# Attention score bias from the score banks' own matmuls, with tanh reading PSUM in half steps

## The diff under test

The distance bias becomes part of the score banks: a matmul over 32 rows (nine of them not zero: the slope in three bfloat16 parts times the tile distance, the same three times the key's position in its tile, and slope times query position in three parts times one) opens each bank, and the score matmul accumulates onto it. A step falls into two halves of two key tiles, which use two banks each; one tanh over 1024 columns reads the two banks straight from PSUM, and one exp over 1024 columns follows. The shifts on VectorE, their tables and the bias operand of tanh are gone. The next scores of a half wait for that half's tanh. There are four buffers of probabilities of half a step in place of two of a whole one. The causal mask is one multiply for each half, the division one reciprocal of 512 columns. To make room for the new tables, one pair of rotation tables takes the place of two, so chunk 2 is projected first and chunk 0 second, and each chunk's tables are loaded once the chunk before has been rotated.

```diff
-ORDER = (0, 2, 3, 4, 1, 5, 6, 7)
+ORDER = (2, 0, 3, 4, 1, 5, 6, 7)
...
-         + [("Q", 0, h) for h in range(16)] + chunk_items(2, "TKV") + chunk_items(3, "TKV")
-         + chunk_items(4, "TKV") + [("Q", 4, h) for h in range(16)]
+         + [("Q", 1, h) for h in range(H)] + chunk_items(2, "TKV") + chunk_items(3, "TKV")
+         + chunk_items(4, "TKV") + [("Q", 4, h) for h in range(H)]
...
+def diagonals(w):
+
+    return sum(1 for v in range(w + 1) if STEPS[v // 2][0] == STEPS[v // 2][2])
+
+
+def half_items(w):
+
+    items = step_items(w // 2)
+    cut = (len(items) + 1) // 2
+    return items[cut:] if w % 2 else items[:cut]
+
+
+def last_rotation(ci):
+
+    return ("Q", ci, H - 1) if ci in (1, 4) else ("K", ci, 3)
...
+def bf16_parts(v):
+
+    v = np.asarray(v, dtype=np.float32)
+    hi = v.astype(BF)
+    r = v - hi.astype(np.float32)
+    mid = r.astype(BF)
+    return [hi, mid, (r - mid.astype(np.float32)).astype(BF)]
...
-    abias = np.zeros((128, H * 8), dtype=np.float32)
-    for h in range(H):
-        for b in range(8):
-            abias[:, h * 8 + b] = np.float32(
-                np.float64(CS) * np.float64(SLOPES[h]) * (b * -512.0))
...
+    slope = np.array(SLOPES, dtype=np.float32)
+    biasq = np.zeros((4, 32, H, 128), dtype=BF)
+    for r, part in enumerate(bf16_parts(slope)):
+        biasq[:, r], biasq[:, 3 + r] = part[:, None], part[:, None]
+    for r, part in enumerate(bf16_parts(-slope[:, None] * p[None, :].astype(np.float32))):
+        biasq[:, 6 + r] = part
+    biasq = biasq.reshape(128, H * 128)
     in_maps = []
...
+        biask[:, 0:3] = (128 * near[:, None] - 512 * np.arange(8)[None, :]).astype(BF)[:, None, :, None]
+        biask[:, 3:6] = p.astype(BF)
+        biask[:, 6:9] = 1.0
+        biask = biask.reshape(128, 1024)
         in_maps.append(dict(
             x_all=xs, wq=wqt, wk=wkt, wv=wvt,
...
     at(o, "lnfm1", [128, DC * 512], BF16)
+    for i in (0, 1):
+        o = at(o, f"u{i}", [128, 1024], F32)
     for i in range(4):
-        o = at(o, f"u{i}", [128, 512], F32)
-    for i in (0, 1):
-        o = at(o, f"pr{i}", [128, 2048], BF16)
+        o = at(o, f"pr{i}", [128, 1024], BF16)
     o = at(o, "rt1", [128, 512], F32)
     o = at(o, "rt2", [128, 512], F32)
-    for n_ in ("cosa", "sina", "cosb", "sinb"):
+    for n_ in ("cos", "sin"):
         o = at(o, n_, [128, 512], F32)
+    o = at(o, "biasq_sb", [128, H * 128], BF16)
     assert o <= 169 * KB
...
-    o = at(o, "dist_sb", [128, 512], F32)
+    o = at(o, "biask_sb", [128, 1024], BF16)
     o = at(o, "causal_sb", [128, 512], BF16)
-    o = at(o, "abias_sb", [128, H * 8], F32)
     o = at(o, "dsb", [128, 512], F32)
     for i in (0, 1):
         o = at(o, f"bst{i}", [128, 24], F32)
...
-    return P.b["lnfm1" if ci == 1 else "lnfm0"]
-
-
-def probs(P, n, i):
-
-    return P.b[f"pr{n % 2}"][:].rearrange("p (h k q) -> p h k q", h=4, k=4)[:, :, i, :]
+    return P.b["lnfm1" if ci == 0 else "lnfm0"]
+
+
+def probs(P, w, i):
+
+    return P.b[f"pr{w % 4}"][:, i * 512:(i + 1) * 512]
...
-    def scores(n):
+    def scores(w):
+
+        n, half = divmod(w, 2)
         k, g, bq = STEPS[n]
-        if n:
-            e.wait_ge(s["stt"], 4 * n)
-        a = 4 if k >= 4 else 0
-        e.wait_ge(s["rope"], 4 * roped(("Q", a, 4 * g + 3)) + 4)
+        if w >= 2:
+            e.wait_ge(s["tanh"], w - 1)
+        else:
+            e.wait_ge(s["atab"], 48)
+        for j in range(2):
+            r = 32 * (2 * half + j)
+            e.matmul(pf(P, 2 * half + j), b["biask_sb"][r:r + 32, (k - bq) * 128:(k - bq + 1) * 128],
+                     b["biasq_sb"][r:r + 32, g * 512:(g + 1) * 512], start=True, stop=False)
+        e.wait_ge(s["rope"], 4 * roped(("Q", 4 if k >= 4 else 1, 4 * g + 3)) + 4)
         last = max(ORDER.index(st // 4) for st in quad(bq))
         e.wait_ge(s["rope"], 4 * roped(("K", last, g)) + 4)
-        for i, st in enumerate(quad(bq)):
-            m = e.matmul(pq[:, i * 512:(i + 1) * 512], key_tile(P, g, st), q_cols(P, k, g), start=True, stop=True)
+        for j in range(2):
+            m = e.matmul(pf(P, 2 * half + j), key_tile(P, g, quad(bq)[2 * half + j]), q_cols(P, k, g),
+                         start=False, stop=True)
         m.then_inc(s["qk"], 1)
 
-    def weighted(n):
+    def weighted(w):
+        n, half = divmod(w, 2)
         k, g, bq = STEPS[n]
         if bq == k:
-            e.wait_ge(s["mask"], 4 * diagonals(n))
+            e.wait_ge(s["mask"], diagonals(w))
         else:
-            e.wait_ge(s["expo"], 4 * n + 4)
-        if bq == 0 and n:
+            e.wait_ge(s["expo"], w + 1)
+        if bq == 0 and half == 0 and n:
             e.wait_ge(s["cevac"], 4 * k + g)
             e.wait_ge(s["dcopy"], 4 * k + g)
         last = max(ORDER.index(st // 4) for st in quad(bq))
         e.wait_ge(s["vevac"], valued(("V", last, 3)) + 1)
-        for i, st in enumerate(quad(bq)):
-            first, end = bq == 0 and i == 0, bq == k and i == 3
-            e.matmul(P.p4[:], value_tile(P, st)[:, g * 128:(g + 1) * 128], probs(P, n, i), start=first, stop=end)
-        for i in range(4):
-            first, end = bq == 0 and i == 0, bq == k and i == 3
-            m = e.matmul(P.p5[:], ones[:], probs(P, n, i), start=first, stop=end)
+        first, end = bq == 0 and half == 0, bq == k and half == 1
+        for j in range(2):
+            e.matmul(P.p4[:], value_tile(P, quad(bq)[2 * half + j])[:, g * 128:(g + 1) * 128], probs(P, w, j),
+                     start=first and j == 0, stop=end and j == 1)
+        for j in range(2):
+            m = e.matmul(P.p5[:], ones[:], probs(P, w, j), start=first and j == 0, stop=end and j == 1)
         m.then_inc(s["pv"], 1)
 
     for item in ITEMS[:NPRE]:
         project(item)
     scores(0)
-    for n in range(NSTEP):
-        if NFRONT <= n < NSTEP - 1:
-            scores(n + 1)
-        for item in step_items(n):
-            project(item)
-        if n < NFRONT:
-            scores(n + 1)
-        weighted(n)
+    scores(1)
+    for w in range(2 * NSTEP):
+        if w < 2 * NFRONT and w % 2 == 0:
+            for item in step_items(w // 2):
+                project(item)
+        if w + 2 < 2 * NSTEP:
+            scores(w + 2)
+        if w >= 2 * NFRONT:
+            for item in half_items(w):
+                project(item)
+        if w:
+            weighted(w - 1)
+    weighted(2 * NSTEP - 1)
...
-                e.wait_ge(s["proj"], ended(ITEMS[place(item) - 1]))
+                e.wait_ge(s["proj"], ended(item))
...
-        e.wait_ge(s["pv"], n + 1)
+        e.wait_ge(s["pv"], 2 * n + 2)
...
-    e.wait_ge(s["atab"], 48)
-
-    def expo(n, h):
-        e.wait_ge(s["tanh"], 4 * n + h + 1)
-        if n >= 2 and h == 0:
-            e.wait_ge(s["pv"], n - 1)
-        e.activation(out=b[f"pr{n % 2}"][:, h * 512:(h + 1) * 512], in_=b[f"u{h}"][:], func=AF.Exp, scale=SOFTCAP
-                     ).then_inc(s["expo"], 1)
-
-    for n in range(NSTEP):
-        k, g, bq = STEPS[n]
-        for h in range(4):
-            c = (4 * g + h) * 8 + k - bq
-            e.wait_ge(s["stt"], 4 * n + h + 1)
-            e.activation(out=b[f"u{h}"][:], in_=b[f"u{h}"][:], func=AF.Tanh, scale=CS, bias=b["abias_sb"][:, c:c + 1]
-                         ).then_inc(s["tanh"], 1)
-            if h:
-                expo(n, h - 1)
-            elif n > NFRONT:
-                expo(n - 1, 3)
-                for item in step_items(n - 1):
+
+    def expo(w):
+        e.wait_ge(s["tanh"], w + 1)
+        if w >= 4:
+            e.wait_ge(s["pv"], w - 3)
+        e.activation(out=b[f"pr{w % 4}"][:], in_=b[f"u{w % 2}"][:], func=AF.Exp, scale=SOFTCAP).then_inc(s["expo"], 1)
+
+    for w in range(2 * NSTEP):
+        n, half = divmod(w, 2)
+        e.wait_ge(s["qk"], w + 1)
+        if w >= 2:
+            e.wait_ge(s["expo"], w - 1)
+        e.activation(out=b[f"u{half}"][:], in_=P.pq[:, half * 1024:(half + 1) * 1024], func=AF.Tanh, scale=CS
+                     ).then_inc(s["tanh"], 1)
+        if w and not (w <= 2 * NFRONT and half == 0):
+            expo(w - 1)
+        if w < 2 * NFRONT:
+            if half:
+                expo(w)
+                for item in step_items(n):
                     project(item)
-        if n and bq == 0:
-            leave(n - 1)
-        if n <= NFRONT - 1 or n == NSTEP - 1:
-            expo(n, 3)
-            for item in step_items(n):
-                project(item)
+                if n:
+                    leave(n - 1)
+        else:
+            if half and STEPS[n][2] == 0:
+                leave(n - 1)
+            if w > 2 * NFRONT:
+                for item in half_items(w - 1):
+                    project(item)
+    expo(2 * NSTEP - 1)
     leave(NSTEP - 1)
...
-        cos, sin = (b["cosa"], b["sina"]) if c < 2 else (b["cosb"], b["sinb"])
+        cos, sin = b["cos"], b["sin"]
         ps = pf(P, 6 + first_bank(item) % 2)
         if kind == "K" and i == 0:
```

(91 more changed lines are left out.)

## What the kernel has to compute

```python
q = rope(split_heads(ln(x) @ Wq))        # 16 heads of 128
k = rope(split_heads(ln(x) @ Wk))        # 4 groups of 128, each used by 4 heads
v = split_heads(ln(x) @ Wv)
s = einsum('bhtd,bhsd->bhts', q, k)
s = (s - slope[h] * abs(t_pos - s_pos)) / sqrt(128)
s = 30.0 * tanh(s / 30.0)
s = where(causal, s, -inf)
ctx = softmax(s) @ v
x = x + ctx @ Wo + bo
wq = ternary_quant(W)                    # groups of 64, scale = mean(abs), values -1, 0, 1
x = x + rms_norm(silu(ln(x) @ gate.T) * (ln(x) @ up.T)) @ proj.T
```

## The kernel as it stood

| | before |
|---|---|
| measured time, median | 3074.02 us |
| time of the profiled execution | 3064.25 us |
| its span on the slowest core, core 4 | 3062.7 us |
| granted TensorE clock of that core, mean | 0.918 |
| busy: TensorE, VectorE, ScalarE | 2601.1, 1943.9, 1692.4 us |
| VectorE shifts with distance (L815) | 576, 375.8 us |
| tanh and exp (L648, L640) | 576 each, 410.7 and 353.9 us |
| score, value and row-sum matmuls (L469, L485, L488) | 576 each |
| tanhs (four to a step) from 0 to 420, to 600, to 800, to 1000 us, and after | 68, 81, 110, 116, 204 |

### Profiler output for the unedited kernel

The page is one execution under the profiler, slowest core; times in us unless marked ns, Lnnn a source line. Parts: engine busy times, 40 slices in busy tenths (PEclk is TensorE's granted clock), DMA queues, the critical chain, the costliest instruction groups (busy, mean ns, idle before and its releaser), DMA issues.

```text
span 3062.7 us, 36837 instructions; the slowest of 8 cores (3045.6 to 3062.7 us)
## 1 busy us (share of the span) xinstructions
PE 2601.1 (85%) x11392; PEld 1131.7 (37%) x11392; DVE 1943.9 (63%) x2762; ACT 1692.4 (55%) x1964; POOL 162.9 (5%) x324
## 2 busy tenths in 40 slices
PE   3876789767676566667989999999999999999999
PEld 2323334323232122223434444444444444444444
DVE  5466789875664444433576666666666666676775
ACT  1123565677877666654255655656566565444442
POOL 1000000000000000000000000000000000000000
PEclk8888899988887777778999999999999999999999
DMA  9342114110001000019724333333333334545552
GB/s 222 74 76 76 61 57 90 63 56 8 1 1 28 1 1 0 1 41 219 166 42 69 63 68 67 65 69 63 69 66 66 69 63 86 108 93 109 96 110 56
DMA packets 58462, 209.51 MB, mean 68 GB/s; under 512 B 6816, under 2 KB 7072, under 8 KB 54048
## 3 DMA queue, kind: packets, MB, share of 16 engines
q0 software_dynamic: 36720, 135.28, 26.3%
q1 hardware_dynamic: 21552, 71.88, 6.9%
HBM read 325.62 MB, written 16.78 MB: 112 GB/s over the span
## 4 chain that ended last, share of the span: by engine, by line
PE 74%; DVE 12%; issue 6%; DMA 5%; ACT 3%; DVEq 1%; POOL 0%; ACTq 0%; POOLq 0%; SPq 0%
PE pq L567 28%; PE pq L593 14%; PE pf4t L485 5%; PE pf5t L488 5%; PE pq L469 4%; DVE u L815 4%; PE pf4t L513 3%; PE pf5t L513 3%; PE pq L535 2%; DVE dsb L825 2%; DMA wob<-wo 2%; DMA xt<-x_all 2%; DVE bst L765 2%; PE pf6t L456 2%; PE pf7t L456 1%
## 5 line engine op out<-in xcount | busy, mean ns | idle before, releaser
L567 PE MATMUL pq<-ln2x,aw 128*128 128x512 bf16 x4096 | 921.9, 380 | 11.7 <-DVE ln2x L883 11.7
L815 DVE SCALAR_TENSOR_TENSOR u<-dist_sb,pq 128x512 f32<-128x512 f32 x576 | 375.8, 677 | 362.0 <-PE pq L469 331.5
L648 ACT ACTIVATE u<-u,abias_sb 128x512 f32<-128x512 f32 x576 | 410.7, 713 | 349.0 <-DVE u L815 349.0
L567 PEld LDWEIGHTS pq<-ln2x,aw 128*128 128x128 bf16 x4096 | 400.7, 98 | 501.7 <-issue 21.2
L671 ACT ACTIVATE aw<-raw 128x2048 bf16<-128x2048 bf16 x192 | 366.1, 1907 | 379.1 <-PE pq L593 227.5
L485 PE MATMUL pf4t<-pr,vtm 128*128 128x512 bf16 x576 | 207.1, 497 | 301.9 <-ACT pr L640 207.2
L593 PE MATMUL pq<-hn,aw 128*128 128x512 bf16 x2048 | 452.5, 379 | 0.0
L673 ACT ACTIVATE raw<-raw 128x2048 bf16<-128x2048 bf16 x192 | 366.8, 1910 | 18.4 <-ACT aw L671 1.1
L640 ACT ACTIVATE pr<-u 128x512 bf16<-128x512 f32 x576 | 353.9, 615 | 0.0
L593 PEld LDWEIGHTS pq<-hn,aw 128*128 128x128 bf16 x2048 | 200.1, 98 | 241.9
L754 DVE TENSOR_TENSOR aw<-aw,raw 128x2048 bf16<-128x2048 bf16 x192 | 235.3, 1226 | 34.2 <-DVE aw L750 34.2
(11 more groups left out here) (104 smaller groups left out, 2127.2 us busy)
## 6 DMA issues: line engine op xcount, KB each, us to landing
raw<-wt POOLq DMA_DIRECT2D x192, 512.0 KB, 5.1
xt<-x_all SPq DMA_DIRECT2D x32, 1024.0 KB, 5.0
wqh<-wq POOLq DMA_DIRECT2D x32, 512.0 KB, 6.2
wob<-wo POOLq DMA_DIRECT2D x26, 512.0 KB, 17.0
x<-x_ofm SPq DMA_DIRECT2D x4, 2048.0 KB, 41.2
x1s<-x SPq DMA_DIRECT2D x32, 256.0 KB, 10.5
x1l<-x1s SPq DMA_DIRECT2D x16, 512.0 KB, 6.0
out_fm<-obuf SPq DMA_DIRECT2D x32, 256.0 KB, 5.2
```

The source lines that it names most:

```text
L567: m = e.matmul(pf(P, g % 4), chunk(P, blk, c), own(P, "ln2x", c, tc), start=(c == 0), stop=(c == DC - 1))
L648: e.activation(out=b[f"u{h}"][:], in_=b[f"u{h}"][:], func=AF.Tanh, scale=CS, bias=b["abias_sb"][:, c:c + 1]).then_inc(s["tanh"], 1)
L815: e.scalar_tensor_tensor(b[f"u{h}"][:].rearrange("p (k q) -> p k q", q=128), b["dist_sb"][:].rearrange("p (k q) -> p k q", q=128), SLOPES[ ...
```

## Measured

Change in run time: -7.8%.

The kernel after takes 2835.57 us (median) against 3072.12 us for the kernel before, timed beside it: a ratio of 0.9225, interval 0.9185 to 0.9265. Ratios compare undisturbed executions alone; where disturbed ones lift a median, the time of the profiled execution is given beside it.

A forecast was written before the change was run, and what follows sets the result against it. The prediction took TensorE to bound the early part, with VectorE close behind, and a lockstep at low clock the late part. Savings of 115, 75 and 10 us, together 200 of 3074, gave 2870 us, range 2785 to 2965.

The forecast's parts named there:

- the late: After 1000 us: 51 steps go from 7.0 to about 4.7 us each, 115 us saved.
- the middle one: Steps between 600 and 1000 us, bounded by TensorE with projections and the extra matmuls: 75 us saved.
- the early one: Before 600 us: the added matmuls eat what the lighter VectorE gives, leaving 10 us saved.
- one step of the reasoning: Attention loop: four bias matmuls more a step make TensorE denser, so it stays mostly at the upper clock level.
- ScalarE's term: Tanh and exp of a late step: 5.3 us narrow, 4.2 us as four instructions of double width.
- its first argument for the late steps: Double-width tanhs and exps, about 1.0 to 1.1 us each, cut ScalarE's step from 5.3 to 4.2 us.
- group ends and low clock: Allowance in late steps on top of ScalarE's 4.2 us, giving about 4.7 us a step.
- The step that the added matmuls eat what the lighter VectorE gives: Before 600 us: the extra bias matmuls use up what VectorE's removed shifts free, leaving 10 us saved.
- The way to the other side: Costly bias matmuls, TensorE near lower level: steps again 7 us, early part some 60 us longer, 3130 us; slower given 0.03.

## Review

### Why the prediction was right, and where its terms were off

Forecast were 2870 us, range 2785 to 2965; measured were 2835.57 us against 3072.12. The direction, the place and the mechanism were right. Of the three terms the late and the middle one were too small and the early one too large, and one step of the reasoning did not hold: it is not the added matmuls that keep TensorE at the upper clock level.

**The main cause** is the half steps: scores, tanh, exp and sums go in halves, so that TensorE refills the banks of one half while ScalarE works on the other. Before, four score matmuls could not start until VectorE had emptied all four banks, ScalarE had nothing until they came, and TensorE's weighted sums waited for ScalarE in turn. The traces say where each kernel stood (us, median of the cores in the profiled execution, steps counted from 0 and taken at their first tanh):

| | up to step 38 | step 38 to 94 | step 94 to the last tanh |
|---|---|---|---|
| before | 602.8 | 397.0 | 347.9 |
| after | 601.5 | 303.9 | 209.9 |
| half steps, distance on VectorE | 594.6 | 320.3 | 216.7 |
| bias matmul alone, whole steps | 556.6 | 382.2 | 282.8 |
| after, next scores wait for both tanhs | 624.3 | 355.2 | 229.3 |
| after, without bias matmuls | 579.9 | 290.4 | 209.9 |

With the half steps kept and the distance put back on VectorE, the kernel took 0.9298 of the time before (0.9249 to 0.9346), against 0.9225 (0.9185 to 0.9265) for the whole change: 208 of the 231 us that the whole change gains behind step 38 are there. With the whole change kept, but the next scores made to wait for both tanhs of the step before, it took 0.9547: 98 us of the gain of some 237 us were lost by that one wait. Most of that loss lies before step 94, where projections are mixed in; behind it 119 of the 138 us stay, as ScalarE still has an exp of half a step to do while the scores come (at 1002.81 its tanh waited 0.28 us for them). What else carries this late part was tried for the width of the instructions alone (below). The four buffers of probabilities and the new order, in which TensorE issues the scores two half steps ahead, were in both runs and were not tried by themselves; and the run with the distance on VectorE had a third buffer `u` and a tanh without its bias operand, which flatter it. By an estimate from the rows that is at most 36 us (0.17 us, what the last section shows for the buffer, in each of 212 half steps behind step 38) and 29 us (0.1 us in each of 288 tanhs); the 4.9 points that are left are still more than the 4.3 of the bias matmul alone.

**The bias matmul.** The prediction put its gain and that of the halves into one step of the reasoning. Alone, in whole steps, the bias matmul took the kernel to 0.9573, and on top of the half steps it has no gain that the intervals tell apart. So 4.3 and 7.0 points do not add up but give 7.75. Behind step 38 the two overlap, 80 us alone against 208 for the half steps and 231 for both. Before step 38 the bias matmul alone gained 46 us, and of these the whole change has 1: something in it costs time there. A part can be the bias matmuls: alone, four of them stand in a row and the score matmul behind them starts 0.33 us later (1001.99 to 1002.32), in the change they come as two pairs of 0.32 us, by an estimate 12 us in 38 steps. The rest is open; the new order of chunks with its one pair of rotation tables and the half steps were not separated. Without bias matmuls, and with no distance at all, the kernel took 0.9118, so they cost 1.1 points in the kernel after: 22 us before step 38, 14 us up to step 94 and nothing behind it, where ScalarE sets the pace.

**The clock.** The prediction said that TensorE would be denser and so stay at the upper level. It stays there: the granted clock is 1.00 from 800 to 1000 us, where it was 0.83 before. But the added matmuls are not the reason; without them TensorE was busy 152.88 of 200 us instead of 184.44, and the clock was 1.00 all the same. TensorE's waits in the kernel before, from 1000 to 1200 us, at a mean clock of 0.73 (sum us, times, longest us):

```profile
PE pf4t L485 <- ACT pr L640: 60.0, 24, 2.8
PE pf4t L485 <- DVE pr L854: 13.3, 4, 3.3
```

and in the kernel after without its bias matmuls, from 800 to 1000 us:

```profile
PE pf4t L519 <- ACT pr L678: 15.6, 65, 0.2
PE pq L501 <- issue: 13.8, 67, 0.4
PE pf4t L519 <- DVE pr L854: 9.9, 12, 1.0
```

Few pauses of up to 3.3 us before, many of up to 1.0 us after, and only the first kernel falls to the lower level. The busy share differs as well (121.24 of 200 us before), and no run parts the two: with the one wait put back there were pauses of up to 3.7 us from 800 to 1000 us, at 161.35 us busy and a clock of 0.96. The Trainium skill describes, in "TensorE: Matmul & The Clock Gate", section "HAM oscillation — how this bites in real kernels", a matmul loop that waits for a DMA in each round and starts each round at the lower level. The trace agrees in part, with ScalarE in the place of the DMA: after a pause of 2.80 us four value matmuls took 1.86 us (1106.70), after one of 2.45 us 1.02 us (1114.42), so some rounds start low and others do not, and the mean is 0.73. How much the clock is worth by itself: the kernel before, with eight needless matmuls filling the pause in 58 late steps, ran at 0.97 instead of 0.73 from 1000 to 1200 us, took 5.7 instead of 7.0 us for a step, and 0.9748 of the time. So the clock is about half of what the late steps gained (7.0 to 4.2 us), and here it came with the lockstep's pauses; the strongest rival, that the clock is all of it, fell with those 5.7 us.

**ScalarE's term.** A step was to cost 4.2 us of tanh and exp by the copies of 1024 columns. Measured are 1.02 and 1.05 us, and 2.06 us for a half step: 4.1 us. But the narrow form was priced too high, at 4 x (0.71 + 0.62) = 5.3 us. In the kernel before a tanh came every 1.13 us with an exp between, so 4.5 us, since each starts before the last has ended:

```profile
1106.36 0.71 ACT L648 ACTIVATE u<-u,abias_sb 128x512 f32<-128x512 f32 x1
...
1106.97 0.61 ACT L640 ACTIVATE pr<-u 128x512 bf16<-128x512 f32 x1
...
1107.49 0.71 ACT L648 ACTIVATE u<-u,abias_sb 128x512 f32<-128x512 f32 x1
```

And cut back to 512 columns the kernel after took only some 25 us more (0.9307). The saving by width, which the prediction made its first argument for the late steps, is a tenth of the gain.

**The sum.** Late, 50 steps: 115 us forecast, 138 measured, since a step took 4.2 us and not 4.7. The mis-sized part is the 0.5 us a step for group ends and low clock: the clock stayed at 1.00, and a group end puts two copies between two half steps, 0.97 us (899.47 to 900.44) once in seven or eight steps, 0.13 us a step. Middle, step 38 to step 94: 75 us forecast, some 94 measured. The prediction gave no working for these 75, so no part of them can be called the wrong one; but one price in it was too high, the bias matmul's 0.225 us. In the trace after, a pair of them lets the next matmul start 0.32 us behind its first (905.73 to 906.05), where a pair of value matmuls at the upper level takes 0.43 (900.80 to 901.23). The Trainium skill says in "TensorE: Matmul & The Clock Gate", section "Part 3: Packing small matmuls — row/col tiling", that matmuls on different groups of 32 rows run at the same time; the trace agrees, as two of 0.38 us mean stand there in 0.39 us together. Early, up to step 38: 10 us forecast, 1 to 2 measured. That stretch was read as bounded by TensorE with VectorE close behind; the row shows VectorE the busier one from 420 to 600 us (156.27 us against 151.83 of 180). The step that the added matmuls eat what the lighter VectorE gives came out, as without them 22 us more are gained there; that 46 us are there for the bias matmul in whole steps was not seen.

**The way to the other side** was that bias matmuls would cost more than full ones and keep TensorE near the lower level. They cost less (0.32 against 0.43 us a pair), and the level rose.

### What to carry to other kernels

When three engines hand one set of banks around, look at whether two of them wait in turn: a line that shows ScalarE idle for the scores and TensorE idle for the exp is the sign. Here splitting the set in two, with the next fill queued behind the first reader, brought 7.0 points, and taking one of the three engines out of the loop 4.3. Two cures of the same wait must not be added up: try each alone, and look at each stretch by itself, since here the second cure alone was better early (46 us) and far worse late. And a low clock in such a loop can come with the lockstep; filling the pauses with needless matmuls is a quick way to see how much of the time it is.

### What the runs showed of the hardware that was not expected

Two buffers `u` cost ScalarE its overlap. In the kernel after, a tanh may start only when the exp just ahead of it has ended, as it writes the buffer which that exp reads: tanh at 904.56, exp at 905.48, next tanh at 906.62, so 0.92 and 1.14 us, 2.06 together. With a third buffer (the half steps with the distance put back on VectorE, where no tanh waits for that exp) the starts are 1000.01, 1000.96 and 1001.90: 0.95 and 0.94 us, 1.89 together, for instructions of the same length. The two kernels differ in more than the buffer, so that it is the wait is argued from the starts and not tried by itself. The Trainium skill says in "ScalarE: Activation LUTs", section "What ACT_TABLE_LOAD costs", that ACTIVATEs in a row overlap by some 93 ns; the trace agrees where nothing is waited for (1.04 us long, 0.95 apart) and shows the loss where one waits for the other (1.05 us long, 1.14 apart).

The same section of the Trainium skill prices a bias that is a `[128,1]` tile at some 93 ns. The trace agrees: in the kernel before, the tanhs with such a bias took 711 ns for 512 columns from 1000 to 1200 us and the exps without one 613, 98 ns less, both reading SBUF. The tanhs without it, which read PSUM, took 596 to 598 ns in two other runs.
